# Column loads of three steps in 2 KB packets, and token ranks from running sums over the tiles

## What was changed

Host-side copies of the columns of steps 2, 3 and 4 are laid out in blocks of 512 tokens, and the loads of these steps read them; one block of one partition and one row of columns is 2 KB. The bytes loaded and their place in SBUF stay the same. The ranks: VectorE forms, in three additions on the one-hot array, the sums over up to 2, 4 and 8 tiles, and TensorE does two matmuls where it did nine.

```diff
+BLOCK_STEPS = (2, 5)
+LOAD_BLOCK = STEP_TOKENS // 2
...
+        sums2 = sb("sums2", [P, 2 * TS + 1, E], BF16)
+        sums4 = sb("sums4", [P, 2 * TS + 1, E], BF16)
+        sums8 = sb("sums8", [P, TS + 1, E], BF16)
...
+        def columns_from(whole, blocks, m):
+            first, end = BLOCK_STEPS
+            if first <= m // 2 < end:
+                return blocks[m // 2 - first, m % 2].rearrange("q p t -> p q t")
+            return whole[m // 2, m % 2]
+
+        def columns_to(place, m):
+            first, end = BLOCK_STEPS
+            if first <= m // 2 < end:
+                return place.rearrange("p a (b t) -> p (a b) t", t=LOAD_BLOCK)
+            return place
...
             def load_ctx(m):
                 k, turn = input_buffer(m)
                 act.wait_ge(c_scored, 2 * half_before(m) + 2)
-                act.dma_start(c_in[:, k, :, :], ctxT[m // 2, m % 2]).then_inc(c_loaded[k], 16)
+                act.dma_start(columns_to(c_in[:, k, :, :], m), columns_from(ctxT, ctxT_blocks, m))\
+                    .then_inc(c_loaded[k], 16)
...
             def rank_tokens(s):
-                pe.wait_ge(route, at(ROUTE, s, "onehot"))
+                pe.wait_ge(route, at(ROUTE, s, "sums8"))
                 if s > 0:
                     pe.wait_ge(route, at(ROUTE, s - 1, "counts"))
                 pe.wait_ge(enc, at(ENC, s, "col"))
-                for k in range(TS + 1):
-                    last = nc.tensor.matmul(ps_rank.rearrange("p t e -> p (t e)"),
-                                            (ones_b if k else before_b)[:, :],
-                                            onehot_pad[:, TS - k:2 * TS + 1 - k, :].rearrange("p t e -> p (t e)"),
-                                            start=(k == 0), stop=(k == TS))
+                ranks = ps_rank.rearrange("p t e -> p (t e)")
+                nc.tensor.matmul(ranks, before_b[:, :], onehot_pad[:, TS:, :].rearrange("p t e -> p (t e)"),
+                                 start=True, stop=False)
+                last = nc.tensor.matmul(ranks, ones_b[:, :], sums8[:, :, :].rearrange("p t e -> p (t e)"),
+                                        start=False, stop=True)
                 last.then_inc(ranked, 1)
...
                 tt(onehot, key[:, :, :], best_key[:, :].unsqueeze(2).to_broadcast([P, TS, E]),
                    ALU.is_equal).then_inc(route, 1)
+                routed(s, "onehot")
+                tt(sums2[:, TS:2 * TS, :], onehot, onehot_pad[:, TS - 1:2 * TS - 1, :], ALU.add).then_inc(route, 1)
+                routed(s, "sums2")
+                tt(sums4[:, TS:2 * TS, :], sums2[:, TS:2 * TS, :], sums2[:, TS - 2:2 * TS - 2, :], ALU.add)\
+                    .then_inc(route, 1)
+                routed(s, "sums4")
+                tt(sums8[:, 1:TS + 1, :], sums4[:, TS:2 * TS, :], sums4[:, TS - 4:2 * TS - 4, :], ALU.add)\
+                    .then_inc(route, 1)
...
+    def by_block(a):
+        first, end = BLOCK_STEPS
+        a = by_column(a)[first:end].reshape(end - first, 2, P, -1, LOAD_BLOCK)
+        return a.transpose(0, 1, 3, 2, 4)
```

More of the change, by code:

```diff
@@ L98 @@
 SPLIT = ["hi", "rest", "mid", "lo", "cleared"]
-ROUTE = ["best", "is_best", "payload", "key", "best_key", "onehot", "rank", "mean_diff", "rank_own", "counts",
+ROUTE = ["best", "is_best", "payload", "key", "best_key", "onehot",
+         "sums2", "sums4", "sums8", "rank", "mean_diff", "rank_own", "counts",
          "mean_sum", "entry_f", "mean_product", "entry", "var"]
@@ L105, with build @@
 W_CHAIN = ["exp", "exp_floor", "scale_exp", "unscale_exp", "scale", "unscale"]
-def build(nc, x, xT, ctxT, w_T, heads, w_enc, mlp_bias, const, pay, blank, cols, out):
+def build(nc, x, xT, ctxT, xT_blocks, ctxT_blocks, w_T, heads, w_enc, mlp_bias, const, pay, blank, cols, out):
     x_rows = x.rearrange("b s h -> (b s) h")
@@ L376, in load_ctx @@
                 k, turn = input_buffer(m)
-                sp.dma_start(c_first if k == IN_BUFS else c_in[:, k, :, :], ctxT[m // 2, m % 2])\
+                sp.dma_start(columns_to(c_first if k == IN_BUFS else c_in[:, k, :, :], m),
+                             columns_from(ctxT, ctxT_blocks, m))\
                     .then_inc(c_loaded[k], 16)
@@ L381, in load_x @@
                 k, turn = input_buffer(m)
-                sp.dma_start(x_first if k == IN_BUFS else x_in[:, k, :, :], xT[m // 2, m % 2])\
+                sp.dma_start(columns_to(x_first if k == IN_BUFS else x_in[:, k, :, :], m),
+                             columns_from(xT, xT_blocks, m))\
                     .then_inc(x_loaded[k], 16)
@@ L491, in load_x @@
                 act.wait_ge(x_scored, 2 * half_before(m) + 2)
-                act.dma_start(x_in[:, k, :, :], xT[m // 2, m % 2]).then_inc(x_loaded[k], 16)
+                act.dma_start(columns_to(x_in[:, k, :, :], m), columns_from(xT, xT_blocks, m))\
+                    .then_inc(x_loaded[k], 16)
             act.wait_ge(const_in, 16)
@@ L796, in _ @@
             nc.vector.memset(onehot_pad[:, :, :], 0.0)
+            for sums in (sums2, sums4, sums8):
+                nc.vector.memset(sums[:, :, :], 0.0)
             nc.vector.memset(enc_tab[:, :], 0.0)
@@ L1167 @@
         "ctxT": by_column(ctx),
+        "xT_blocks": by_block(x),
+        "ctxT_blocks": by_block(ctx),
         "w_T": expert_w.reshape(E, H, HC, P).transpose(0, 3, 2, 1).reshape(E, P, HC * H),
```

## The program it belongs to

```python
def _L0_xattn_ref(decoder_states, encoder_states, step, mlp_weight, mlp_bias):
    w_enc, w_dec = (w[:DIM], w[DIM:])                     # w = mlp_weight[0]
    enc_proj = encoder_states @ w_enc
    dec_proj = decoder_states @ w_dec
    return dec_proj[:, :, None] + enc_proj[:, None, :] + mlp_bias[0]

def _L0_ffn_ref(x, gate_w, expert_w):
    scores = jnp.einsum('bsh,eh->bse', x, gate_w)
    chosen = jnp.argmax(scores, axis=-1)
    onehot = jax.nn.one_hot(chosen, gate_w.shape[0], dtype=x.dtype)
    expert_out = jnp.einsum('bsh,efh->bsef', x, expert_w)
    return x + jnp.einsum('bsef,bse->bsf', expert_out, onehot)

x = x + _L0_xattn_ref(_layernorm(x), ctx_1024, 0, mlp_weight, mlp_bias)
x = x + _L0_ffn_ref(_layernorm(x), gate_w, expert_w)
```

## Baseline

| what | value |
|---|---|
| time, median of 3 runs (lowest to highest) | 633.25 us (632.42 to 635.19) |
| the profiled execution: its time, its span | 636.4 us, 634.1 us |
| busy share of the span: PE, DVE, ACT, POOL | 88%, 74%, 54%, 66% |
| DMA share and GB/s, 20 to 40 us, 60 to 80 us, 80 to 100 us | 1.01 at 372, 1.03 at 398, 0.67 at 239 |
| first matmul of the first tile with the weights; of the second tile | 93.33 us; 106.32 us |
| ScalarE's queue issues the four loads of step 2 | from 47.02 us, 0.86 us for two and 0.95 us for two |
| ScalarE sums and splits weights | from 31.54 to 70.7 us, without a pause from 46.84 to 60.4 us |
| SyncE's queue issues the eight weight loads | from 8.17 us, 14.22 us in all, behind eight column loads of about 0.5 us each |
| rank matmuls of step 2 on TensorE | from 76.65 us |

### Profiler output for the unedited kernel

How to read it: one execution, slowest core, us unless ns; L and a number is a source line. 1 busy time by engine, 2 the same in 40 slices (tenths; PEclk the granted TensorE clock), 3 DMA queues, 4 the chain that set the end, 5 groups by cost and what they waited for, 6 DMA issues and landing times.

```text
span 634.1 us, 14434 instructions
## 1 busy us (share of the span) xinstructions
PE 557.1 (88%) x3815; PEld 291.7 (46%) x3870; DVE 470.7 (74%) x1422; ACT 344.1 (54%) x671; POOL 417.3 (66%) x404
## 2 busy tenths in 40 slices
PE   4702565999999999999999999999999989999993
PEld 2301232545555555555545554555555545555551
DVE  2367983787878888888878786878787959786761
ACT  1068562555555656565555555555555656666740
POOL 2362555767777777777767777777777777757331
PEclk9955586999999999999999999999999989999998
DMA  8999984887989898989897989786827364443110
GB/s 306 422 339 393 406 315 134 214 282 227 303 208 324 201 321 203 316 213 318 202 306 203 320 203 320 203 290 171 266 66 196 78 198 164 144 117 121 68 74 7
DMA packets 59114, 145.29 MB, mean 229 GB/s; under 512 B 32796, under 2 KB 33180, under 8 KB 49824
## 3 DMA queue, kind: packets, MB, share of 16 engines
q0 software_dynamic: 25776, 67.54, 35.0%
q10 hardware_dynamic: 8064, 58.72, 27.8%
q1 hardware_dynamic: 25200, 18.11, 9.2%
HBM read 112.42 MB, written 35.83 MB: 234 GB/s over the span
## 4 chain that ended last, share of the span: by engine, by line
PE 75%; DMA 11%; POOL 6%; issue 4%; DVE 1%; ACT 1%; SPq 1%; POOLq 0%; ACTq 0%; DVEq 0%
PE ps_mm L739 51%; PE ps_lnT L718 9%; POOL queue L441 5%; PE ps_e L615 5%; DMA meta<-queue 4%; PE ps_x L647 4%; DMA xb<-in_x,meta 4%; PE ps_bcast L710 2%; DMA queue<-payload,entry 2%; PE ps_rows L701 1%; DMA c_in<-in_ctxT 1%; PE ps_route L687 1%; PE ps_x L655 1%; ACT ln L553 1%; DVE res L1090 1%
## 5 line engine op out<-in xcount | busy, mean ns | idle before, releaser
L739 PE MATMUL ps_mm<-w_all,hiT 128*128 x1080 | 324.4, 382 | 0.5
L739 PE MATMUL ps_mm<-w_all,loT 128*128 x540 | 205.8, 381 | 0.0
L454 POOL DMA_INDIRECT xb<-in_x,meta x136 | 147.4, 1084 | 76.4 <-issue 31.5
L561 ACT ACTIVATE hiT<-ps_lnT 128x512 f16<-128x512 f32 x135 | 80.6, 597 | 187.1 <-PE ps_lnT L718 187.1
L460 POOL DMA_INDIRECT out<-res,meta x135 | 136.6, 1012 | 64.2 <-issue 35.4
L441 POOL DMA_INDIRECT queue<-payload,entry x128 | 129.6, 1012 | 67.8 <-issue 35.1
L1090 DVE SCALAR_TENSOR_TENSOR res<-ps_mm,pick_scale,xb 128x512 f32<-128x512 f32 x135 | 101.4, 751 | 92.6 <-PE ps_mm L739 91.0
L739 PEld LDWEIGHTS ps_mm<-w_all,hiT 128*128 128x128 f16 x1080 | 100.0, 98 | 127.2 <-issue 27.1
L531 ACT ACTIVATE junk<-xb,meta 128x512 bf16<-128x512 f32 x136 | 97.0, 713 | 34.2 <-DMA xb<-in_x,meta 30.7
L1076 DVE SCALAR_TENSOR_TENSOR xb<-xb,delta,ps_bcast 128x512 f32<-128x512 f32 x136 | 100.6, 740 | 13.6 <-PE ps_bcast L710 10.7
L553 ACT ACTIVATE ln<-xb,ln_bias,rstd 128x512 f32<-128x512 f32 x135 | 108.3, 802 | 0.0
(11 more groups left out here) (118 smaller groups left out, 423.2 us busy)
## 6 DMA issues: line engine op xcount, KB each, us to landing
c_in<-in_ctxT ACTq DMA_DIRECT2D x28, 1024.0 KB
x_in<-in_xT ACTq DMA_DIRECT2D x28, 1024.0 KB, 8.1
w_all<-in_w_T SPq DMA_DIRECT2D x8, 1024.0 KB, 30.2
c_in<-in_ctxT SPq DMA_DIRECT2D x3, 1024.0 KB
x_in<-in_xT SPq DMA_DIRECT2D x3, 1024.0 KB, 10.9
meta<-queue SPq DMA_DIRECT2D x136, 3.0 KB, 3.3
xb<-in_x,meta POOLq DMA_INDIRECT x136, 6.9
out<-res,meta POOLq DMA_INDIRECT x135
```

What stands on the lines that cost most here:

```text
L454: pool.indirect_dma_start(xb[:, n % X_BUFS, :], None, x_rows, bass.IndirectOffsetOnAxis(ap=meta[:, n, 0:1].bitcast(U32), axis=0), bounds_c ...
L561: nc.scalar.activation(hiT[:, n % 2, :], ps_lnT[:, :], ACT.Copy).then_inc(hi_set, 1)
L739: last = nc.tensor.matmul(ps_mm[:, n % 2, :], lhs[:, n % 2, xs], w[:, bass.ds(e, 1), here].rearrange("p a h -> p (a h)"), start=(k == 0), ...
```

## On the chip

Run time went down by 0.53%.

| | median us | lowest to highest, runs | ratio to before (95% interval) |
|---|---|---|---|
| before | 632.41 | 629.06 to 636.06, 19 | |
| with the change | 629.42 | 627.74 to 631.87, 19 | 0.9947 (0.9931 to 0.9964) |

By the ratio the kernel became 3.4 us faster (0.53% of 632.41; 2.3 to 4.4 us by the interval). The profiled execution has a span of 627.1 us against 634.1 us.

What follows compares the result with a forecast made beforehand. The prediction took the start-up until 106 us, then TensorE, 97 to 99% busy, to set the end. From 633.25 us it took 3.8 us for ranks and 4 us for the start-up: 625.5 us, 8 times in 10 between 617 and 632.

Steps and rivals of the forecast that it cites:

- 4 us from the start-up: Start-up, until the second tile multiplies at 106 us: small packets behind 2 KB column packets land sooner, saving 4 us.
- The rank term: TensorE after 106 us: seven of nine rank matmuls go, 0.36 us a step over some 13 steps; 3.8 us in the sum.
- That little comes back through VectorE: VectorE, about 80% busy: three small additions a step, some tenths of a microsecond in one slot of eight, cost little.
- The strongest way to a slower kernel: Step 2 loads at 47 us: ScalarE's queue fills, ScalarE stands still some 8 us, about 637 us; slower by over 0.5%: 0.07.

## Review

### Why the prediction missed

The prediction said 625.5 us, 7.75 us (1.2%) off a 633.25 us kernel, from two terms: 3.8 us from fewer rank matmuls and 4 us from an earlier start. The change measured 3.4 us (ratio 0.9947, 0.9931 to 0.9964). The direction was right, and the gain was less than half of what was forecast. The measured 629.42 us lies between the 617 and 632 us that were given because that range was wide, not because both terms were there.

**Main cause of the gain: seven rank matmuls fewer per step on TensorE, which sets the pace from 106 us on.** With the rank part alone (two rank matmuls and VectorE's three additions, loads as before) the kernel ran at a ratio of 0.9953 (0.9932 to 0.9975), 3.0 us faster than the kernel before on that chip, nearly the whole gain. With the same additions and nine matmuls it took 630.25 us, with two 627.53 us. The 2 KB packets alone gave 1.0016 (0.9988 to 1.0043), nothing that can be measured.

**The step that failed: 4 us from the start-up.** The start-up runs until the second tile multiplies at 106 us; before that, a first fetch brings metadata of 24 bytes a packet, GpSimd writes step 2 into the queue in DRAM, and a second fetch reads it back for the gather of the second tile's rows. It was argued that the small packets take turns with the column packets, so packets a quarter as long let the first metadata in earlier (a fetch of 8 to 12 us, not 26.3 us), and that some 3 us of this plus 1 to 3 us of shorter landings reach the second tile. The first half happened: with the change 731 packets of the metadata's queue came through between 50 and 58 us against 268, the first fetch was through by 62 us, some 8 us after its last issue, and the queue writes of step 2 began 4.1 us earlier (over all traces at 79.0 to 82.6 us with 8 KB packets and at 77.1 to 78.5 us with 2 KB packets). One reading in it was off: 0.41 us a small packet was an average, and in the kernel before 654 packets passed from 62 to 64 us while the last 44 took until 80.8 us.

The second half did not happen: the last of the queue writes took 7.0 us to land against 4.1 us, the gather itself 3.4 against 3.5 us, and of 4.5 us lead 1.0 us was left when that gather started, a size by which this start also differs between kernels with the same loads: the second tile comes at 104.5 to 106.3 us in the four traces with 8 KB packets, and at 104.8 to 105.9 us in the three with 2 KB packets and step 5 loaded as before.

What I had missed is that the metadata, the queue writes and the gathers share the DMA engines with 2 MB of step 5's columns, issued from about 78 us on and not needed until some 50 us later. 2 KB packets for steps 5 and 6 too did not help (ratio 1.0011, 0.9984 to 1.0038; second tile at 105.9 us). 2 KB packets for steps 2 to 4, with nine rank matmuls and these 2 MB issued at 98 us, brought the second tile to 101.3 us and the whole to a ratio of 0.9967 (0.9941 to 0.9994). So column data in flight held the second fetch, and not the size of its packets. Whether the later issue gives the same with 8 KB packets was not run.

The Trainium skill, in "DMA: Bandwidth & Descriptors", section "Queues, rings and completion order", states that each DMA engine goes round the queues that have work and changes only between packets. The trace agrees for the first fetch: from 56 to 60 us the metadata's queue and the column queue passed 226 packets each before, and 700 and 702 with the change. For the second fetch the kernel with 2 KB packets up to step 6 (second tile at 105.9 us) shows that the length of a turn was not what decided.

**The rank term: right cause, size too large.** It was said to be 0.36 us a step over 13 steps, less a little that VectorE takes back, 3.8 us. The seven matmuls cost 0.22 us a step by the start of the next group (0.38 us before, 0.16 us after), and an undisturbed step went from 32.30 to 32.07 us; over the 12 steps whose ranks come after 106 us (not 13) that is 2.7 us. I had scaled the busy time of the nine, 0.46 us, by seven ninths, but some 0.17 us of each busy stretch is the shown end of its last matmul (0.20 us long, where the next begins 0.03 us behind it); that end stays whatever the count, and the next group starts inside it. With 28 more such matmuls in each step, the next group started 0.91 us later, 32.5 ns for each. The Trainium skill, in "TensorE: Matmul & The Clock Gate", section "Back-to-back issue gap", gives columns / 2.4 + 2.5 ns for an isolated matmul at the full clock; for 72 columns that is an estimate of 32.5 ns. The 28 stood back to back, each with its weight load and at a granted clock of 1.00, and not isolated; at 32.5 ns each they came to the same.

**That little comes back through VectorE** held: the three additions, done and awaited with nine matmuls kept, gave a ratio of 0.9982 (0.9952 to 1.0012), which leaves them at most 0.8 us.

**The strongest way to a slower kernel**, ScalarE's queue filling up with 12 loads of four times as many packets, came only in small: the second column load of `x` for step 2 took 2.73 us to issue at 48.5 us, the others at most 1.23 us, and ScalarE split weights meanwhile (its instruction of 1.99 us at 47.97 us is followed by one at 49.86 us). With the 2 KB packets alone that load took 4.20 us to issue, and ScalarE was idle for 0.35 us behind it. It did not stand still for 8 us.

### What to carry to other kernels

Price matmuls that are taken away by the distance between starts, from the group to the next group, not by their share of a busy time: the last one's tail is in the busy time and stays. Here that is 0.22 us against 0.36 us for seven. In a start-up with saturated DMA engines, a transfer that comes earlier is worth what the next transfers keep of it: count the bytes ahead of the last one, and look first at loads issued long before their use. Here cutting packets alone gained nothing that can be measured, and moving 2 MB on top of it 2.1 us; moving them alone was not measured. A loop with occasional waits in it can absorb part of added work, so the price of work put in is not simply the price of work taken out, and both are best read from undisturbed steps.

### What was not expected of the hardware

With 2 KB column packets in turn with the small ones, the DMA engines moved less: 369 GB/s between 52 and 60 us with the blocks alone, against 418 GB/s with the ranks alone (8 KB packets), and 371 against 419 GB/s in the kernels after and before; the four other traces have 368 and 370 against 418 and 420 GB/s. That is 0.4 MB in 8 us, about 1 us of transfer. It fits with the engines running empty later although the loads were issued at the same times (the last at 85.35 us with the blocks alone and 85.47 us with the ranks alone): 86 against 2 GB/s between 94 and 96 us. Whether it is the whole of that difference was not tested.

Waits inside the steady loop vanish when the loop is slowed: with 0.91 us more per step, eleven steps had none, where the kernel before had 3.4 us of them in its trace, four other kernels with nine rank matmuls 1.1 to 1.8 us, the kernel after 2.0 us (354.08 us from step 4 to step 15, of which ten steps of 32.07 and one of 31.39 us make 352.1 us) and the kernel with the ranks alone 1.3 us. That is one trace each.
